# Attention steps written out, and a new order of work at the passage from attention to experts

**Profile.** One profiled execution on the slowest core, in us unless ns is written; L12 is line 12 of the kernel. 1 busy time (PEld: TensorE's weight loads), 2 busy tenths in 40 slices (PEclk: granted clock), 3 DMA queues, 4 the chain that ended last, 5 costly groups with the idle time before them and its releaser, 6 DMA issues. The chain is left out here.

```text
span 974.1 us, 26323 instructions
## 1 busy us (share of the span) xinstructions
PE 888.2 (91%) x7836; PEld 660.1 (68%) x7837; DVE 733.4 (75%) x2705; ACT 587.0 (60%) x1356; POOL 422.6 (43%) x410
## 2 busy tenths in 40 slices
PE   4799999998999999999999599999999899999960
PEld 2255766656666576575666388898888788988840
DVE  5738899996898988999998788665567765555574
ACT  4147466573565654746557588765677566666653
POOL 8228056464553745547447314322223523322323
PEclk8789999998999999999999799999999999999995
DMA  6894212525024242250315342332223333322374
GB/s 191 253 228 126 67 46 78 120 67 134 25 77 122 67 114 41 67 133 1 114 64 166 138 131 46 51 50 46 45 45 72 84 46 54 50 48 45 49 234 146
DMA packets 60501, 89.72 MB, mean 92 GB/s; under 512 B 8796, under 2 KB 49904, under 8 KB 59344
## 3 DMA queue, kind: packets, MB, share of 16 engines
q1 hardware_dynamic: 44772, 60.74, 22.3%
q0 software_dynamic: 13728, 21.90, 12.1%
q10 hardware_dynamic: 1876, 5.51, 1.7%
HBM read 52.53 MB, written 35.47 MB: 90 GB/s over the span
## 5 line engine op out<-in xcount | busy, mean ns | idle before, releaser
L2093 DVE CUSTOM_DVE_ANT_0 junk<-sm,mask_ts 128x512 bf16<-128x512 f32 (+3 forms) x512 | 221.1, 484 | 20.9 <-PE sm L1452 19.7
L1170 ACT ACTIVATE arena_b<-st 128x512 f32<-128x512 f32 x320 | 180.7, 596 | 83.1 <-PE st L1414 80.2
L1012 POOL DMA_INDIRECT sums<-arena_b x64 | 108.6, 1696 | 259.5 <-DVE arena_b L2317 249.5
L2279 DVE TENSOR_TENSOR arena_b<-arena_b 128x256 f16<-128x256 f32 (+1 forms) x280 | 111.7, 411 | 92.2 <-ACT arena_b L1252 89.3
L1412 PE MATMUL st<-arena_a 128*128 128x384 f16 (+3 forms) x512 | 127.2, 302 | 7.6 <-issue 4.5
L1615 PE MATMUL st<-arena_b,arena_a 128*128 128x256 f16 (+1 forms) x840 | 112.1, 270 | 14.0 <-DVE arena_b L1973 12.3
L1452 PE MATMUL sm<-arena_a 128*128 128x512 f16 (+3 forms) x512 | 117.0, 309 | 4.0 <-DVE maxes L2093 3.1
L1628 PE MATMUL pv<-arena_a,arena_b 128*128 x816 | 111.6, 273 | 0.0
L1615 PE MATMUL sm<-arena_b,arena_a 128*128 128x256 f16 (+1 forms) x840 | 111.3, 269 | 0.0
L1628 PE MATMUL sm<-arena_a,arena_b 128*128 x792 | 108.8, 273 | 0.0
L1248 ACT ACTIVATE arena_b<-sm,arena_b 128x256 f32<-128x256 f32 (+1 forms) x140 | 65.3, 466 | 63.2 <-PE sm L1615 48.8
(11 more groups left out here) (388 smaller groups left out, 1703.5 us busy)
## 6 DMA issues: line engine op xcount, KB each, us to landing
arena_b<-slots SPq DMA_DIRECT2D x32, 260.0 KB, 2.8
arena_a<-w SPq DMA_DIRECT2D x8, 1024.0 KB, 7.1
arena_b<-x_tr SPq DMA_DIRECT2D x8, 512.0 KB, 3.8
q_rows<-arena_b SPq DMA_DIRECT2D x32, 128.0 KB
k_rows<-arena_b SPq DMA_DIRECT2D x32, 128.0 KB
res<-x_tok POOLq DMA_DIRECT2D x8, 512.0 KB, 6.4
sums<-res SPq DMA_DIRECT2D x8, 512.0 KB, 3.4
arena_a<-q_rows SPq DMA_DIRECT2D x30, 128.0 KB
```

What stands on the lines that cost most here:

```text
L1012: pool.indirect_dma_start(sums, bass.IndirectOffsetOnAxis(ap=token_now[:, 1 - par, m:m + 1], axis=0), y_out[1 - par][:, m, :], None, compu ...
L1170: act.activation(probs[:, q, :], st_ps[piece % 2][:, :], ACT.Exp, scale=SCORE_SCALE).then_inc(exp_done, 1)
L2093: last = dve.tensor_tensor_reduce(junk[:, n % 3, at:at + width], sm_ps[n % 3][:, at:at + width], mask_ts[:, T - width:T], 1.0, NEG, ALU.ad ...
L2279: dve.tensor_tensor(g_lo[par][:, hc, 0:rows], g_32[:, hc % 4, 0:rows], g_hi[par][:, hc, 0:rows], ALU.subtract).then_inc(hid_done, 1)
```

**Old kernel.**

- device time, median of 3 runs: 983.36 us (975.73 to 985.7)
- the profiled execution: 976.08 us, span 974.1 us
- TensorE (PE) matmul busy: 888.2 us, 91%
- VectorE (DVE): 733.4 us, 75%
- ScalarE (ACT): 587.0 us, 60%
- GpSimd (POOL): 422.6 us, 43%
- granted TensorE clock, mean: 0.961 of full speed

**Task.**

```python
# x: 8 sequences x 512 tokens x 256; 16 heads
seq_out = softmax(q @ k.T * scale + causal) @ v
rd_M    = einsum('bhti,bhtij->bhtj', rd, M_all)          # memory read by each token
score_M, score_M2 = sum(rd_M * rd, -1), sum(rd_M * rd_M, -1)
mem_score = (1 - alpha) * score_M + alpha * score_M2
gated = mean(sigmoid(mem_score * mem_scale) * gate, -1)
x = layernorm(x + (seq_out + gated * mem_val) @ out_w.T + out_b)
topk, idx = top_k(x @ wr + br, 2)                        # 2 of 4 experts
y = gelu(x @ w1[e] + b1[e]) @ w2[e] + b2[e]              # 256 -> 1024 -> 256
x = layernorm(x + sum(softmax(topk) * (y[idx] - c[idx] + sum(c))))
```

**Change tried.** The loop over steps 2 to 5 is written out, so that the program has these four steps one after the other with constant counts. In the last step the first expert rows come ahead of the third and fourth weight split (before, they came last), and the memory scores are left out of it. They are done in two halves in the fifth expert tile instead (counted from 0), at its two points, and the stages that stood there move: the last weight split goes into tile 4, the exponential of the last memory gates into tile 6.

```diff
-        (4, 0): [("weights", 12), ("weights", 13)], (4, 1): [("weights", 14)],
-        (5, 0): [("weights", 15)], (5, 1): [("last_memory_gates", 0)],
-        (6, 0): [("o_tokens", 0)], (6, 1): [("o_tokens", 1)],
+        (4, 0): [("weights", 12), ("weights", 13)], (4, 1): [("weights", 14), ("weights", 15)],
+        (5, 0): [("last_memory_scores", 0)], (5, 1): [("last_memory_scores", 1)],
+        (6, 0): [("last_memory_gates", 0), ("o_tokens", 0)], (6, 1): [("o_tokens", 1)],
...
+        last_stages = [s for s in stages if s[0] != "memory_scores"]
+        last_stages.remove(("first_rows", 0))
+        last_stages.insert(last_stages.index(("first_weights", 2)), ("first_rows", 0))
...
-            for stage, n in first_stages if at == 0 else stages:
+            for stage, n in first_stages if at == 0 else last_stages if at == B else stages:
...
-            with eng.Fori(0, (B - 4) // 2) as k:
-                step(Count(k, 2, 2), 0, True, True, True)
-                step(Count(k, 2, 3), 1, True, True, True)
-            step(B - 2, 0, True, True, True)
+            for i in range(2, B - 1):
+                step(i, i % 2, True, True, True)
...
-                def memory_scores(b):
-                    links = [0]
+                def memory_scores(b, first=True, second=True):
+                    links = [0 if first else 4]
...
-                    dve.wait_ge(dve_chain_m, n_of(NM * (b + 1)))
-                    s_chain(dve.tensor_tensor(rp, rdm[:, :, :], lines[:, 1, :, ::-1], ALU.mult))
...
+                    if first:
+                        dve.wait_ge(dve_chain_m, n_of(NM * (b + 1)))
+                        s_chain(dve.tensor_tensor(rp, rdm[:, :, :], lines[:, 1, :, ::-1], ALU.mult))
...
+                    if not second:
+                        return
...
-                            "o_tokens": o_out, "z": z, "last_gates": lambda _: gates(i - 2), "early_table": early_table, "late_table": late_table}
+                            "o_tokens": o_out, "z": z, "last_gates": lambda _: gates(i - 2), "last_memory_scores": lambda n: memory_scores(i - 2, n == 0, n == 1), "early_table": early_table, "late_table": late_table}
```

More of the change, by code:

```diff
@@ L2143, in s_wait @@
                         dve.wait_ge(dve_chain_s, n_of(NS * b + links[0]))
-                    dve.wait_ge(dve_chain_m, n_of(NM * (b + 1)))
-                    s_chain(dve.tensor_tensor(rp, rdm[:, :, :], lines[:, 1, :, ::-1], ALU.mult))
[L2147 to L2152, removed]
+                    if first:
+                        dve.wait_ge(dve_chain_m, n_of(NM * (b + 1)))
+                        s_chain(dve.tensor_tensor(rp, rdm[:, :, :], lines[:, 1, :, ::-1], ALU.mult))
+                        s_wait()
+                        s_chain(dve.tensor_reduce(s12[:, 0, :], rp, AX.X, ALU.add))
+                        s_wait()
+                        s_chain(dve.tensor_tensor(rp, rdm[:, :, :], rdm[:, :, :], ALU.mult))
+                        s_wait()
+                        s_chain(dve.tensor_reduce(s12[:, 1, :], rp, AX.X, ALU.add))
+                    if not second:
+                        return
+                    if not first:
+                        s_wait()
                     s_chain(dve.tensor_scalar(s12[:, 0, :], s12[:, 0, :], alpha[:, 0:1], None, ALU.mult))
```

**Outcome.** Faster: a run takes 1.0% less time than it did.

The kernel after takes 969.79 us (966.44 to 972.31, 8 runs) beside 978.53 us (973.37 to 985.7, 8 runs) for the kernel before. The ratio is 0.9899 with a 95% interval of 0.9871 to 0.9926: about 1% faster, 7 to 13 us.

The account below looks back on a forecast made before the run. TensorE was taken to set the pace, with two waits to shorten: 3.5 us at the loop's jump plus 7 at the passage to the experts, 10.5 us off 983.4, about 973 us, range 963 to 981.

Parts of the forecast that it names:

- Loop: Attention loop's jump back at 237.4 us: writing it out removes a 4.5 us TensorE wait and lowered clock, net 3.5 us.
- the clock after it: Behind the wait at the attention loop's jump: the lowered clock costs about 1 us, which goes too.
- The give-back: At the former jump: TensorE, arriving 4.5 us sooner, probably meets the residual tile wait, 1.9 us at a later step.
- The rival that straight code stalls in each step: Attention steps written out: instruction fetch stalls each of four steps 4.5 us, giving 991 us; held unlikely, no separate chance.
- Passage: Change from attention to experts: first expert tile starts at 543.2 instead of 549.25, 6 us, plus 1 us of clock.
- The extra 1 us for a shorter stretch at the lowered clock: At the change from attention to experts: a shorter cold stretch of the clock saves 1 us beyond the 6 us.
- VectorE is under two thirds busy, so I charge nothing: Fifth expert tile, where the memory scores reappear: VectorE has room for them, so no cost is counted.

Follow-up runs that it names:

- before once more: The kernel before, unchanged, in one more profiled execution: 978.07 us.

**Why the prediction was right, and where its terms were off.**

The time fell by 1.0% (ratio 0.9899, 0.9871 to 0.9926; 978.53 to 969.79 us), against a forecast of 10.5 us off. The forecast time of 973 us was counted from 983.4 us, the median of three executions; that eight give 978.53 is why the measured time lies below it. The main cause is that two waits of TensorE went. One stood at the jump back of the attention loop, 3.8 to 5.2 us in all four profiles of kernels with the loop and in none of the four without it. The other stood ahead of the first expert tile, 11.65 us with the memory scores in front of it and 5.57 us without. Each part alone was timed: the loop written out alone gave 6.3 us (ratio 0.9936, 0.9912 to 0.996), the new order at the passage alone 6.4 us (0.9935, 0.991 to 0.996).

Loop. The forecast took off 4.5 us of wait and 1 us of lowered clock behind it, and gave 2 us back because a TensorE that comes sooner would wait for the residual tile (the input that is added behind the attention): 3.5 us net. The wait was right, the clock after it was under-sized: from the output transposes of step 3 to those of step 4 the first profiles show 66.71 us before and 60.27 after, 6.4 us and not 5.5 (65.8 to 67.4 us in the four profiles with the loop). The give-back is real, but an earlier TensorE is not shown to be its reason. The residual tile is requested behind GpSimd's scatter and lands sooner or later from one execution to the next; with the loop TensorE waited 0.9 to 2.3 us for it in all, written out 1.2 to 7.9 us. In two of the four profiles without the loop it waited 3.03 and 3.67 us at 185 and 187 us, ahead of the place where the jump had been, and with the lowered clock behind it the stretch from step 3 to step 4 took 65.0 and 65.7 us: nearly the whole gain was gone there. The mean attention stretch over four profiles each is 369.9 us with the loop and 366.0 without, single ones lie from 361.8 to 371.7 and overlap: about 3.9 us stay, beside the forecast's 3.5, and 6.3 us by the measured times, whose interval (3.9 to 8.6 us) just reaches it. The rival that straight code stalls in each step was not seen: no profile without the loop has a wait without releaser.

Passage, forecast 6 us of wait: it was 6.08 us, but not by the way that the prediction described. It had the subtraction for the low half of the first expert rows held up by GpSimd's addition, and the two weight splits behind it undisturbed. That subtraction has one input in PSUM (where TensorE leaves its results) and took 0.69 us in the middle of the addition; the two splits, with both inputs in SBUF (the working memory of the engines), were stretched from 2.35 to 3.68 us. Measured from TensorE's last work ahead of the wait, the rows were done 2.0 us sooner than forecast and the splits took 1.3 us longer, behind a wait of 0.25 us: that the sum still fits is luck. The Trainium skill, "SBUF — State Buffer", section "Who interferes with whom", has this: VectorE with two SBUF inputs contends with a GpSimd instruction that reads SBUF; with at most one, outside the two-port modes, it does not contend with GpSimd. The trace agrees in both cases. Putting the rows ahead of the splits did next to nothing: with the rows back behind them, and all else as in the kernel after, the wait was 6.06 us and the ratio 0.99.

The extra 1 us for a shorter stretch at the lowered clock did not come. By windows of 1 us the clock was at its lower level (1.2 of 2.4 GHz) for about 3.8 us from the start of the first expert tile in the kernel before, and for about 3.5 us in the kernel after. The first twelve matmuls took 2.74 us in both.

The step that failed is "VectorE is under two thirds busy, so I charge nothing" for the memory scores that move into tile 5. Its busy share was read rightly (in the first profile of before VectorE is busy 7.2 of the 11.4 us from the rows of tile 6 to those of tile 7, where the scores go). But from the rows of tile 1 to those of tile 9 the three profiles with the scores there and the long scatter take 93.8 us on average, the two with the long scatter and without them 92.0: 1.8 us lost. Part of it is the clock. These windows of the kernel after (busy us of TensorE matmul, weight load, VectorE, ScalarE and GpSimd with their instructions, granted clock, DMA share, GB/s) are those around the wait for rows in tile 5:

```profile
594.00:595.50 1.50, 0.03 (x1) 0.03 (x1) 1.50 (x5) 0.00 (x0) 0.00 (x0) 1.00 0.52 163
595.50:597.00 1.50, 1.50 (x9) 1.15 (x10) 1.50 (x6) 0.00 (x0) 1.27 (x1) 0.61 0.00 0
597.00:599.00 2.00, 2.00 (x11) 1.40 (x10) 1.90 (x5) 1.32 (x3) 1.95 (x1) 0.50 0.03 8
599.00:601.00 2.00, 2.00 (x19) 1.71 (x18) 1.48 (x4) 0.84 (x2) 1.75 (x1) 0.94 0.60 66
```

And these are the same place in the kernel with only the loop written out:

```profile
605.00:606.70 1.70, 0.02 (x1) 0.02 (x1) 1.70 (x7) 0.62 (x1) 1.00 (x1) 1.00 0.46 149
606.70:608.20 1.50, 1.50 (x14) 1.36 (x15) 1.46 (x2) 0.17 (x1) 1.50 (x1) 1.00 0.00 0
608.20:610.20 2.00, 2.00 (x21) 1.80 (x19) 1.11 (x2) 1.98 (x5) 1.70 (x2) 1.00 0.11 12
```

TensorE stood 2.09 us in the first and 2.23 us in the second, and only in the first did the clock fall afterwards, to half: PEclk short of 1 by 0.39, 0.50 and 0.06 over 1.5, 2 and 2 us makes 1.7 us. All three profiles with the scores in tile 5 and the long scatter show this fall; the two without the scores do not. It began right behind the wait, before the scores did (at 596.97 us), so the scores' own busy time is not shown to be the cause; what decides it stays open.

But the clock is not the whole reason. With two weight splits of tile 4 made light (their low parts left zero), the clock did not fall there in either kernel, and from the rows of tile 1 to those of tile 9 the kernel after still took 90.70 us, the kernel before 89.16. Of these 1.5 us 1.2 lie between the rows of tile 6 and those of tile 7. First the kernel after with the light splits, then the kernel before with them:

```profile
599.27 2.35 DVE L1729 SCALAR_TENSOR_TENSOR arena_a<-arena_a 128x1024 f16<-128x1024 f32 x2
...
602.54 0.65 PE L1340 MATMUL ms<-ident,arena_b 128*128 128x128 f32 x4
...
602.83 3.22 POOL L1013 DMA_INDIRECT sums<-arena_b  x1 [7.12 <-DVE arena_b L2326]
...
615.07 0.66 PE L1340 MATMUL ms<-ident,arena_b 128*128 128x128 f32 x4 [0.96 <-DMA arena_b<-slots]
```

```profile
604.31 2.42 POOL L1012 DMA_INDIRECT sums<-arena_b  x1 [6.02 <-DVE arena_b L2320]
...
605.52 0.60 PE L1339 MATMUL ms<-ident,arena_b 128*128 128x128 f32 x4
...
616.87 0.60 PE L1339 MATMUL ms<-ident,arena_b 128*128 128x128 f32 x4
```

The last weight split, which had to make room for the scores, now runs on VectorE ahead of this scatter (two splits, 2.35 us, where there was one). So the scatter starts 0.15 to 0.30 us behind TensorE's row transposes in the four profiles with the moved stages, and 0.7 to 1.2 us ahead of them in the four without, and the rows for the next tile are requested later. The pair of scatters took no longer with the scores (5.3 us beside 4.7 to 5.8), so the rows point to the moved split and not to the scores; no run moves it alone. Where the clock fell, TensorE came later by itself and the wait of 0.96 us did not show, so the two losses do not add up. By these rows it is not VectorE's busy share that counts there, but what stands ahead of the scatter on it.

So the terms are: loop about 3.9 us (forecast 3.5) and passage 6.08 - 1.8 = 4.3 us (forecast 7) by the traces, 8.2 us in all; by the measured times 9.9 us (0.0101 of 978.53), with 7 to 13 allowed. The two parts alone sum to 12.7 us; the difference lies inside their intervals, and a loss from putting them together is not shown.

Between the two first profiles 5.7 us seem to be given back in the expert part (15.09 us ahead at the rows of tile 1, 9.4 at the end). This is only in part the change's doing: 1.8 us are the loss told above, 1.2 us lie at the end, where VectorE waited 4.15 instead of 3.00 us for the summed rows (2.8 to 3.2 us in the four profiles with the loop, 3.4 to 4.2 in the four without; why stays open), and about 2.2 us are one scatter of GpSimd that took 5.36 us in the kernel after and 2.75 us in the first profile of the kernel before. A second profile of the unchanged kernel before shows 5.36 us there as well, with 1.64 us of wait for rows. With two splits made light in that place the scatter fell to 3.09 us in the kernel after (967.46 us) and to 2.84 us in the kernel before (975.66 beside 978.35 us); neither gain is clear of noise by the times alone.

**What to carry to other kernels.**

A loop's jump back can stop TensorE, VectorE and ScalarE together, 3.8 to 5.2 us here; look for a wait without releaser where the loop's rounds meet, and count the lowered clock behind it. Not every loop pays: at the jumps back of the one over the expert tiles, in the same kernel, TensorE did not wait. When work is moved off the path, ask what else the waiting instruction needs: here two splits set the new floor of 5.6 us, and whether the rows came ahead of them or behind hardly mattered. Where work is moved to, look not only at how busy the engine is there, but at which instruction it now delays. Before a difference between two profiles is explained, profile the unchanged kernel once more: the kinder execution may be the one of before.

**What the hardware showed that was not expected.**

A scatter issued by GpSimd is held while VectorE runs instructions with two SBUF inputs without a pause. In four cases it ended 1.43 us after the last of such a run: 585.17 to 586.60 us (the kernel after, tile 4), 599.17 to 600.60 (before once more, tile 4), 610.74 to 612.17 (the same, tile 5), 597.57 to 599.00 (before, tile 4). It is no exact rule: the second scatter in tile 4 of the first profile of before ended 1.09 us after its run. The Trainium skill, "SBUF — State Buffer", section "Who interferes with whom", infers that tensor_tensor leaves descriptor generation alone; here runs of tensor_tensor and scalar_tensor_tensor held the scatter, so for such a scatter the measurement decides.

At the loop's jump TensorE, VectorE and ScalarE all stood (0.00 us busy each in the window from 236 to 237 us of the kernel before). The profile shows nothing that they waited for. The loop over the expert tiles, two tiles a round, jumps back three times between 813 and 886 us of the same profile, and TensorE has no wait of 0.15 us or more there. In that time the kernel's queues moved one DMA packet of the kind "instruction"; in the 5 us around the attention loop's jump, from 233 to 238 us, they moved four. That speaks for instructions being fetched at the jump back of the long loop body, but no run tests it.
